# A graph network and mixture-of-experts kernel: the dispatched row also carries its normalised copy

**Trace summary.** How to read it: one execution, slowest core, us unless ns; L and a number is a source line. 1 busy time by engine, 2 the same in 40 slices (tenths; PEclk the granted TensorE clock), 3 DMA queues, 4 the chain that set the end, 5 groups by cost and what they waited for, 6 DMA issues and landing times. The chain is left out here.

```text
span 421.2 us, 7416 instructions
## 1 busy us (share of the span) xinstructions
PE 391.9 (93%) x2596; PEld 346.5 (82%) x2596; DVE 328.6 (78%) x1096; ACT 213.2 (51%) x424; POOL 209.1 (50%) x199
## 2 busy tenths in 40 slices
PE   7999999999999999999999999998999999999930
PEld 6888887877877878878888887998898999999930
DVE  5687978979879779779778757975987878787870
ACT  3544543634544444445444453665767575757630
POOL 2112453543534524523523412267778888378774
PEclk9999999999999999999999999999999999999985
DMA  7960433423324135113112015104231221221001
GB/s 232 345 234 2 130 123 100 121 76 108 112 69 121 52 106 145 52 50 93 44 53 60 17 50 150 43 9 133 59 90 32 59 75 52 74 61 52 4 19 32
DMA packets 50196, 36.23 MB, mean 86 GB/s; under 512 B 4644, under 2 KB 44554, under 8 KB 50160
## 3 DMA queue, kind: packets, MB, share of 16 engines
q1 hardware_dynamic: 39216, 25.98, 20.9%
q0 software_dynamic: 4608, 6.64, 4.9%
q10 hardware_dynamic: 6336, 3.15, 2.7%
HBM read 19.52 MB, written 19.17 MB: 92 GB/s over the span
## 5 line engine op out<-in xcount | busy, mean ns | idle before, releaser
L422 POOL DMA_INDIRECT out<-y,res_row x80 | 97.8, 1223 | 31.4 <-issue 23.8
L375 POOL DMA_INDIRECT slots<-row,slot_no x64 | 65.4, 1022 | 66.3 <-DVE slot_no L731 45.0
L514 ACT ACTIVATE hid<-bank,b_t 128x512 f32<-128x512 f32 (+1 forms) x100 | 56.9, 608 | 43.1 <-PE bank L899 42.6
L1075 PE MATMUL bank<-w_sb,hid 128*128 128x128 f32 x640 | 75.3, 275 | 0.0
L1075 PEld LDWEIGHTS bank<-w_sb,hid 128*128 128x128 f32 x640 | 73.3, 192 | 0.0
L471 ACT ACTIVATE h_h<-bank 128x512 fp32r<-128x512 f32 x64 | 38.3, 599 | 57.1 <-PE bank L899 57.1
L348 POOL TENSOR_TENSOR rstd<-ve,minus_half 128x4 f32<-128x4 f32 x16 | 16.6, 1034 | 75.0 <-DVE ve L611 75.0
L895 PE MATMUL bank<-ah_h,gw_h 128*128 128x512 f32 x128 | 53.1, 415 | 0.3 <-DVE h_l L642 0.3
L899 PE MATMUL bank<-ah_l,gw_h 128*128 128x512 f32 x128 | 50.3, 393 | 0.0
L896 PE MATMUL bank<-ah_h,gw_l 128*128 128x512 f32 x128 | 50.0, 391 | 0.0
L642 DVE SCALAR_TENSOR_TENSOR h_l<-bank,h_h 128x512 fp32r<-128x512 f32 x64 | 43.6, 683 | 2.9 <-ACT h_h L471 2.5
(11 more groups left out here) (121 smaller groups left out, 858.6 us busy)
## 6 DMA issues: line engine op xcount, KB each, us to landing
slots<-no_row SPq DMA_DIRECT2D x4, 1320.0 KB, 8.6
row<-in_x SPq DMA_DIRECT2D x16, 256.0 KB, 3.1
out<-row SPq DMA_DIRECT2D x16, 256.0 KB, 3.3
taken<-slots SPq DMA_DIRECT2D x15, 264.0 KB, 3.1
xin<-in_x ACTq DMA_DIRECT2D x12, 256.0 KB, 2.9
w_in<-in_L_ffn_w SPq DMA_DIRECT2D x8, 256.0 KB, 4.5
w_sb<-in_L_ffn_w SPq DMA_DIRECT2D x8, 256.0 KB, 4.7
taken<-slots SPq DMA_DIRECT2D x10, 132.0 KB, 3.1
```

The costliest lines, as they stand in the source:

```text
L375: nc.gpsimd.indirect_dma_start(out=slots, out_offset=bass.IndirectOffsetOnAxis(slot_no[g % 2][:, j:j + 1], 0), in_=row[g % 2][:, j, :], in ...
L422: nc.gpsimd.indirect_dma_start(out=out_rows, out_offset=bass.IndirectOffsetOnAxis(res_row[n % YR][:, t:t + 1], 0), in_=y[n % YR][:, t, :], ...
L514: nc.scalar.activation(hid[:, k, cols], ps_h[k][:, cols], ACT.Relu, bias=b1_t[:, e * FC + k:e * FC + k + 1]).then_inc(hid_set, 1)
L1075: op = mm(ps_y[n % 2][:, t * P:(t + 1) * P], hid[:, k, t * P:(t + 1) * P], w2_sb[:, e, k, :], start=k == 0 and t == 0, stop=k == FC - 1 an ...
```

**Timings so far.**

| | before |
|---|---|
| median of 3 runs | 423.33 us (422.9 to 423.77) |
| profiled execution, its own time | 422.91 us |
| its span | 421.2 us |
| TensorE matmul busy | 391.9 us (93%) |
| VectorE busy | 328.6 us (78%) |
| ScalarE busy | 213.2 us (51%) |
| GpSimd busy | 209.1 us (50%) |
| moved by DMA | 36.23 MB, 86 GB/s mean |

**Reference program.**

```python
# x: (64, 128, 128); adj: (128, 128); E = 8 experts, F = 512
x = x + gnn(layernorm(x))            # three layers: adj^2 applied to h @ W (128 -> 256 -> 512 -> 128)
h = layernorm(x).reshape(T, 128)     # T = 8192 tokens
logits = h @ gate_w + gate_b
idx = argmax(softmax(logits)); prb = its probability
pos = running count of idx within its expert - 1;  kept = pos < C      # C = 1.25 * T / E = 1280
hmid = relu(buf[e] @ w1[e] + b1[e])  # buf: expert slots filled with the kept tokens
y = (hmid @ w2[e] + b2[e]) * prb * kept
y = nan_to_num(y, nan=0, posinf=1e4, neginf=-1e4)
return x + y
```

**Modification.** The row in a slot becomes 258 numbers: the residual, the normalised row, the probability and the token number. The second normalisation writes straight into that row, the gate and the expert blocks transpose from it, and the blocks' own normalisation is left out. The low part of the first expert matrices is computed by VectorE after the slot numbers and no more by GpSimd. The slots are cleared by two transfers issued by ScalarE; before it was four, issued by SyncE. All loads of x are issued by SyncE, the later ones after the residual of a group. Infinite values are found by a clamp and a combined minimum and maximum, three passes before the copy where there were four. GpSimd's drains among the results come after blocks 8 and 14; there was one, after block 10.

```diff
--- before.py
+++ after.py
@@ -32,12 +32,11 @@
 U32 = mybir.dt.uint32
 AX_X = mybir.AxisListType.X
 LN_EPS = 1e-5
-F32_MAX = 3.4028234663852886e38
 INF_TO = 10000.0
 CAPACITY_FACTOR = 1.25
 
 
-ROW_MEAN, ROW_RSTD, ROW_PROB, ROW_TOKEN, ROW = P, P + 1, P + 2, P + 3, P + 4
+ROW_XN, ROW_PROB, ROW_TOKEN, ROW = P, 2 * P, 2 * P + 1, 2 * P + 2
 
 
 def uses(g):
@@ -71,7 +70,7 @@
     TILES = [sum(nt for _, _, nt in pieces) for pieces in BLOCKS]
     RING = 6
     YR = 6
-    CLEARS = 4
+    CLEARS = 2
     NO_TOKEN = float(2 * T)
     DROP = float(1 << 20)
     assert W == 512 and NG % 2 == 0 and NG >= 12 and J2 == 4 and E % 2 == 0 and 4 <= E <= NG - 6 and (NT - HEAD) % 4 == 0 and BACK * W <= CAP - HEAD * P and CAP % P == 0 and E * CAP % (CLEARS * P * GB) == 0 and J1 == 2 and FC == 4 and HEADS <= RING - 2 and NB >= HEADS + 6
@@ -136,7 +135,8 @@
         row = [sb(f"row{i}", [P, GB, ROW]) for i in range(2)]
         stat2 = sb("stat2", [P, GB, 6])
         ve2 = sb("ve2", [P, GB])
-        xn2 = sb("xn2", [P, GB, D])
+        mv2 = sb("mv2", [P, GB, 2])
+        rstd2 = sb("rstd2", [P, GB])
         xn2_t = sb("xn2_t", [P, W])
         logit = sb("logit", [P, GB, E])
         top_logit = sb("top_logit", [P, GB])
@@ -160,15 +160,13 @@
         w2_sb = sb("w2_sb", [P, E, FC, P])
         b2_sb = sb("b2_sb", [P, E, P])
         taken = [sb(f"taken{i}", [P, 4, ROW]) for i in range(RING)]
-        xe = sb("xe", [P, 4, D])
         xe_h = sb("xe_h", [P, W], F32R)
         xe_l = sb("xe_l", [P, W], F32R)
         hid = sb("hid", [P, FC, W])
         y_bias = [sb(f"y_bias{i}", [P, 4, D]) for i in range(2)]
         y = [sb(f"y{i}", [P, 4, D]) for i in range(YR)]
         y_bad = sb("y_bad", [P, 4, D])
-        y_pos = sb("y_pos", [P, 4, D])
-        y_neg = sb("y_neg", [P, 4, D])
+        y_cut = sb("y_cut", [P, 4, D])
         y_inf = sb("y_inf", [P, 4, D])
         res_row = [sb(f"res_row{i}", [P, 4], U32) for i in range(YR)]
 
@@ -212,11 +210,11 @@
         ln1_link, ln2_link, route_link, slot_link = sem("ln1_link"), sem("ln2_link"), sem("route_link"), sem("slot_link")
 
         w1_h_set, w1_l_set = sem("w1_h_set"), sem("w1_l_set")
-        xe_set, xt_done, xe_h_set, xe_l_set = sem("xe_set"), sem("xt_done"), sem("xe_h_set"), sem("xe_l_set")
+        xt_done, xe_h_set, xe_l_set = sem("xt_done"), sem("xe_h_set"), sem("xe_l_set")
         hid_done, hid_set = sem("hid_done"), sem("hid_set")
         y_done, y_read, y_set, res_set = sem("y_done"), [sem(f"y_read{i}") for i in range(2)], sem("y_set"), sem("res_set")
 
-        y_neg_set, y_inf_set, y_fixed = sem("y_neg_set"), sem("y_inf_set"), sem("y_fixed")
+        y_cut_set, y_inf_set, y_fixed = sem("y_cut_set"), sem("y_inf_set"), sem("y_fixed")
 
         block = ctx.enter_context(nc.Block())
 
@@ -272,22 +270,11 @@
             sp.dma_start(gate_bb[:, :], gate_b.partition_broadcast(P)).then_inc(small_in, 16)
             sp.dma_start(b1_in[:, :], b1.rearrange("e (c p) -> (e c) p", p=P)).then_inc(small_in, 16)
 
-            def clear_slots(part, parts):
-
-                rows = E * CAP // parts
-                dst = slots[part * rows:(part + 1) * rows, :]
-                sp.dma_start(dst.rearrange("(p n g) c -> p n (g c)", p=P, g=GB),
-                             no_row[:, :, :].rearrange("p g c -> p (g c)").unsqueeze(1)
-                             .to_broadcast([P, rows // (P * GB), GB * ROW])).then_inc(slots_clear, 16)
-
             sp.wait_ge(xn_set, GB)
             load_x(2)
-            sp.wait_ge(no_row_set, 2)
-            clear_slots(0, CLEARS)
+            load_row(1)
             sp.wait_ge(xn_set, 2 * GB)
             load_x(3)
-            for part in range(1, CLEARS):
-                clear_slots(part, CLEARS)
 
             def load_taken(n):
                 for e, t0, at, nt in spans(n):
@@ -295,10 +282,9 @@
                     sp.dma_start(taken[n % RING][:, at:at + nt, :], src).then_inc(taken_in[n % RING], 16)
 
             def group(g):
-                if g < NG - 1:
-
-                    if g > 0:
-                        sp.wait_ge(scattered[(g + 1) % 2], 16 * GB * uses(g - 1))
+                if 0 < g < NG - 1:
+
+                    sp.wait_ge(scattered[(g + 1) % 2], 16 * GB * uses(g - 1))
                     if g == NG - BACK:
 
                         sp.wait_ge(scattered[(g - 2) % 2], 16 * GB * uses(g - 2))
@@ -309,6 +295,10 @@
                             load_taken(n)
 
                 sp.wait_ge(x1_set, g + 1)
+                if g + 4 < NG:
+
+                    sp.wait_ge(xn_set, GB * (g + 3))
+                    load_x(g + 4)
                 dst = out_rows[g * W:(g + 1) * W, :].rearrange("(b n) d -> n b d", b=GB)
                 sp.dma_start(dst, row[g % 2][:, :, 0:D]).then_inc(x1_out[g % 2], 16)
                 if g == 1:
@@ -379,13 +369,7 @@
 
             def power2(g):
                 pool.wait_ge(ve2_set, g + 1)
-                nc.gpsimd.tensor_tensor(row[g % 2][:, :, ROW_RSTD], ve2[:, :], minus_half[:, :], ALU.pow
-                                        ).then_inc(rstd2_set, 1)
-
-            def w1_low(e):
-                pool.wait_ge(w1_h_set, e + 1)
-                nc.gpsimd.tensor_tensor(w1_l[:, e, :], w1_in[e % 2][:, :], w1_h[:, e, :].bitcast(F32), ALU.subtract
-                                        ).then_inc(w1_l_set, 1)
+                nc.gpsimd.tensor_tensor(rstd2[:, :], ve2[:, :], minus_half[:, :], ALU.pow).then_inc(rstd2_set, 1)
 
             def heads_loaded():
 
@@ -395,8 +379,6 @@
             def step(i):
                 if i > 0:
                     power2(i - 1)
-                if 3 <= i < 3 + E:
-                    w1_low(i - 3)
                 if i + 3 < NG:
                     power1(i + 3)
                 if i in (8, 12):
@@ -426,7 +408,7 @@
 
             for n in range(NB):
                 results(n)
-                if n == 10:
+                if n in (8, 14):
                     nc.gpsimd.drain()
             for i in range(YR):
                 pool.wait_ge(res_out[i], results_before(NB - 1 - (NB - 1 - i) % YR) + 16 * TILES[NB - 1 - (NB - 1 - i) % YR])
@@ -437,17 +419,22 @@
             def high(dst, src, done):
                 nc.scalar.activation(dst, src, ACT.Copy).then_inc(done, 1)
 
-            def load_x(g):
-
-                act.wait_ge(xn_set, GB * g - GB)
-                src = x_rows[g * W:(g + 1) * W, :].rearrange("(b n) d -> n b d", b=GB)
-                act.dma_start(xin[g % 2][:, :, :], src).then_inc(x_in[g % 2], 16)
+            def clear_slots(part, parts):
+
+                rows = E * CAP // parts
+                dst = slots[part * rows:(part + 1) * rows, :]
+                act.dma_start(dst.rearrange("(p n g) c -> p n (g c)", p=P, g=GB),
+                              no_row[:, :, :].rearrange("p g c -> p (g c)").unsqueeze(1)
+                              .to_broadcast([P, rows // (P * GB), GB * ROW])).then_inc(slots_clear, 16)
 
             act.wait_ge(gw1_in, 16)
             high(gw1_h[:, :], gw1[:, :], w_high)
             act.wait_ge(at_done, 1)
             high(at_f[:, :], ps_f[:, 0:P], at_split)
             high(at_h[:, :], ps_f[:, 0:P], at_split)
+            act.wait_ge(no_row_set, 2)
+            for part in range(CLEARS):
+                clear_slots(part, CLEARS)
 
             def layer_a(g):
 
@@ -526,8 +513,6 @@
 
             def step(i):
                 first, last = i == 0, i == NG - 1
-                if not first and i + 3 < NG:
-                    load_x(i + 3)
                 layer_d(i, 0)
                 layer_d(i, 1)
                 if not first and not last:
@@ -669,18 +654,18 @@
                 dve.wait_ge(ln2_link, 3 * g + 1)
                 v.tensor_copy(r[:, :, ROW_TOKEN], token_no[:, :])
                 for j in range(GB):
-                    op = v.bn_aggr(r[:, j, ROW_MEAN:ROW_MEAN + 2], stat2[:, j, :])
+                    op = v.bn_aggr(mv2[:, j, :], stat2[:, j, :])
                 op.then_inc(ln2_link, 1)
                 dve.wait_ge(ln2_link, 3 * g + 2)
-                v.tensor_scalar(ve2[:, :], r[:, :, ROW_RSTD], LN_EPS, None, ALU.add).then_inc(ve2_set, 1)
+                v.tensor_scalar(ve2[:, :], mv2[:, :, 1], LN_EPS, None, ALU.add).then_inc(ve2_set, 1)
                 v.tensor_scalar(token_no[:, :], token_no[:, :], float(W), None, ALU.add).then_inc(ln2_link, 1)
 
             def ln2_apply(g):
                 r = row[g % 2]
                 dve.wait_ge(rstd2_set, g + 1)
                 for j in range(GB):
-                    v.tensor_scalar(xn2[:, j, :], r[:, j, 0:D], r[:, j, ROW_MEAN:ROW_MEAN + 1],
-                                    r[:, j, ROW_RSTD:ROW_RSTD + 1], ALU.subtract, ALU.mult).then_inc(xn2_set, 1)
+                    v.tensor_scalar(r[:, j, ROW_XN:ROW_XN + D], r[:, j, 0:D], mv2[:, j, 0:1], rstd2[:, j:j + 1],
+                                    ALU.subtract, ALU.mult).then_inc(xn2_set, 1)
 
             def over_experts(a):
                 return a.unsqueeze(2).to_broadcast([P, GB, E])
```

(42 more changed lines are left out.)

**Effect.** New time over old: 1.0084, so slower.

The changed kernel takes 427.0 us (median of five runs, 425.6 to 428.95) against 423.33 us before (five runs, 422.9 to 423.8): a ratio of 1.0084, 95% interval 1.006 to 1.0108, so about 3.6 us slower. The profiled executions have spans of 423.9 us after and 421.2 us before; the profiled one of the changed kernel is the fastest of its five (425.6 us), so its trace holds 2.7 of the 3.6 us. VectorE lost 24.9 us of busy time (328.6 to 303.7) and GpSimd 24.6 us (209.1 to 184.5), and 49.75 MB are moved instead of 36.23.

A forecast was written before the change was run, and what follows sets the result against it. The prediction took TensorE to bound the kernel almost everywhere (391.9 of 421.2 us busy). Its terms, -6.2 - 0.8 + 2 + 0.5 + 0.5 = -4.0 us, gave 419.3 us, range 413 to 425.

The forecast's parts named there:

- the x load's arrival: In all steps: x load behind row load and scatter's end, there at 116.0 for a reader at 116.70; 0.5 us added.
- The main gain: Eight steps with GpSimd's weight subtraction: moving it to VectorE shortens the normalisation beside it, 8 x (1.88 - 1.11) = 6.2 us off.
- The start: At the start: the clear writes about twice the bytes from ScalarE's queue, and loads land later beside it; 2 us added.
- The small gains: Second normalisation (22.6 us of VectorE) and one clamping pass go; TensorE waits only 1.3 us for the former; 0.8 us off.
- The end: GpSimd's chain of scatters: second drain four blocks later, less time to catch up, fewer VectorE passes beside it; 0.5 us added.
- The rival: Twelve steps: wider scattered rows finish later, x load misses its reader by about 0.7 us more; about 427 us; slower 0.14.

**Why the prediction was wrong.**

**Outcome.** The forecast was 419.3 us (413 to 425), a gain of about 1%; measured were 427.0 us, 0.8% slower. The main cause is that the loads of x now arrive after VectorE wants them. With nothing but the issue of the later loads put back to ScalarE at the start of the step, the changed kernel took 418.18 us instead of 427.0, a ratio of 0.9896 to before instead of 1.0084. That is 7.9 us from this one edit.

**The failed step: the x load's arrival.** The forecast took the issue and landing from the narrow-row trace, found the load in place at 116.0 against a reader at 116.70 or 0.7 us earlier, and charged 0.5 us for all steps. It measured about 7.9 us. In each step the order is: the scatter two groups back lands, the row load goes out, then the x load. The landing that the forecast assumed, 3.3 us, was about right (3.4 us); the issue was not. It took the x load to go out 3.5 us after the residual began (112.7, with the residual of that step at 109.16). In steps 3 to 10, the eight steps with a subtraction, it went out 3.8 to 4.9 us after the residual, 4.3 on average, because the row load ahead of it waited for the wide scatter to land. With narrow rows and the same order the average was 3.7 us. The sums of x began 7.25 to 8.4 us after the residual in these steps, where 6.8 us is their time when nothing holds them. TensorE waited for `chosen` for almost the same times, 7.1 us in these steps, so VectorE had no slack in front of it. The forecast had itself computed an arrival without margin (116.0 against 116.0) and charged almost nothing for it. A load that reaches its reader with zero margin has to be charged with the spread of its landing and with everything that the same change adds ahead of it.

**Neither part alone.** The kernel before, with the subtraction moved to VectorE and the x loads made late but its rows narrow, took 419.49 us and had steps of 15.83 us; the changed kernel with early x loads had 15.67 us; late loads and wide rows together had 16.53 us. How the width acts is read from the traces of the two kernels with late loads, over steps 3 to 10. In both, GpSimd ends the issue of the step's last scatter 1.7 us after the residual (in one step 2.45 us, again in both). With wide rows the row load goes out 1.98 us behind that on average, with narrow rows 1.44 us: 0.54 us, which is the landing of the wider scatter. The sums of x begin 7.66 and 6.99 us after the residual, 0.67 us apart, and the steps differ by 0.70 us. The x load's own landing has a median of 3.4 us against 3.1; why it is longer was not isolated.

**The main gain was right.** Moving the subtraction off GpSimd was to give 8 x (1.88 - 1.11) = 6.2 us. With the issue of both the clear and the x loads put back to where it was before, the changed kernel took 418.58 us with the subtraction on VectorE and 424.26 us with it on GpSimd: 5.7 us, steps of 15.67 against 16.42 us. In the changed kernel that gain was all eaten: 16.53 us a step, 0.13 us more than before. In the trace before, one of the four normalisations took up to 1.12 us where the median is 0.34 us. The Trainium skill, page SBUF — State Buffer, section "SBUF: two separate sides", says that GpSimd and some VectorE operations (those in a two-port mode, or with two SBUF inputs) use one shared pair of ports, that the operation which starts first holds it to its end, and that the other is blocked. The trace agrees in the times, though it does not show the mode of the normalisation: GpSimd's 1.28 us subtraction began at 113.02 and ended at 114.30, the normalisation began at 113.28, and it came out 0.77 us longer.

**The start was half sized.** The forecast charged 2 us for the doubled clear. By the third residual the shift was 5.2 us in the changed kernel, and 4.7 us with the x loads put back. The first residual was 4.2 us late. ScalarE's first copy of `ax` came 1.66 us later than before (9.74 against 8.08), of which about 1 us is the issue of the two clearing transfers: with the clear issued by SyncE the copy still came at 8.76. The rest comes with the 4.29 us for which VectorE waits for the x of group 3, a load that landed 15.1 us after its issue. Moving the clear only moved the loss. With the wide clear issued by SyncE and early x loads, the third residual was 5.4 us later than in the kernel before, because of the x of group 4; with half of the clear issued a step later, 5.3 us, because the first scatter waits for it. With the narrow clear and late x loads it was 0.5 us late. So the cost goes with the 10.3 MB wherever they were issued, and not with one queue: the changed kernel's DMA runs at 405 to 417 GB/s from 12 to 36 us, where the kernel before had fallen to 131 GB/s by 28 to 32 us. The narrow clear issued by ScalarE was not run. The Trainium skill, page DMA: Bandwidth & Descriptors, section "Queues, rings and completion order", states that a DMA engine takes turns between queues packet by packet; the trace agrees so far that the load of x for group 3 landed at 29.4 us, while the clear of the other queue, issued ahead of it, ran to 38.7 us. No run here shows the turns themselves, and that page's rule does not say why the load took 15.1 us.

**The small gains.** From the last residual to the last matmul's end the changed kernel is 1.8 us shorter (134.2 against 136.0), where 0.8 us had been put down for the dropped normalisation of the expert blocks (the forecast calls it the second one) and a clamping pass; TensorE's 1.3 us wait for that normalisation is gone, and the rest was not isolated. The end was to cost 0.5 us more because of the later drain, and became 2.6 us shorter: the scatters run to 11.2 us after the last matmul instead of 12.5, and from the last one to the end of the span is 3.6 us instead of 4.8. With the old rows, clamping and drain but the subtraction and x loads moved, it was 12.5 and 4.8 us again. So it belongs to the rows, the clamping or the drains; which of them was not tried. The scatters to the output took 1.06 us each on average instead of 1.22 us, with 1.22 us again in that kernel. Of GpSimd's two drains, now after blocks 8 and 14, the second cost less: 2.96 us of idle time, against 5.43 us at the first.

**The rival came true.** The strongest way to a slower kernel was named: wider rows finish later and the load misses its reader by about 0.7 us in twelve steps, 427 us. The mechanism is what was measured: waits of 0.15 to 1.48 us in ten steps, 0.7 us on average, and 7.9 us in all. It was given too little weight, 0.14 for any slower outcome. That the total of 427 us also fitted is in part luck: the start cost about 3 us more than the forecast's term, and the expert blocks and the end about 4 us less than theirs.

**What to carry to other kernels.**

When a change shortens the path to a reader and in the same edit moves that reader's load behind another transfer, lay both times against the same mark of the step, and treat a margin of a few tenths of a microsecond as a loss in every step. Issue a prefetch from where it waits only for its own buffer. Widening a record in DRAM was paid twice here: in the clear at the start, and in the scatters that hold back buffer reloads. (The expert blocks' loads landed in 3.8 us instead of 3.1, but nothing waited for them.) Before doing it to spare an engine, check that this engine bounds that stage.

**What the runs showed of the hardware.**

A single long wait lowered TensorE's granted clock for some microseconds. In the changed kernel with the wide clear issued by SyncE and the x loads late, TensorE waited 4.9 us for `chosen` (39.6 to 44.5 us), and the granted clock went from 2.4 to 1.2 GHz (1.00 and 0.50 in the rows) while it idled, staying there past its next work (windows: span in us, its length, busy PE, PEclk, DMA share, GB/s):

```profile
40.00:42.00 2.00, 0.00 (x0) 0.99 0.10 29
42.00:44.00 2.00, 0.00 (x0) 0.50 0.00 0
44.00:46.00 2.00, 1.47 (x8) 0.50 0.00 0
46.00:48.00 2.00, 2.00 (x7) 0.50 0.00 0
48.00:50.00 2.00, 2.00 (x17) 0.80 0.19 66
50.00:52.00 2.00, 2.00 (x12) 1.00 0.37 132
```

That step took 22.46 us (29.48 to 51.94) with a wait of 4.9 us; the same step without such a wait takes 15.7 us. So the wait cost 6.8 us, about 1.9 us more than itself. A wait of 2.8 us, in the changed kernel with the issue of both the clear and the x loads put back, did the same in smaller measure: the clock fell after TensorE had started again, to 0.50 from 44 to 46 us, and the step took 20.03 us. A wait of 2.7 us, with half of the clear issued a step later, ended at 54.5 us; the clock was 1.00 until 56 us and 0.50 from 58 to 60 us, and the step took 19.83 us. The 2.2 us wait at the start of the changed kernel, and its longest for `chosen`, 1.6 us, left no such mark: the clock was 1.00 from 30 to 42 us and from 158 to 170 us.

Issuing a large transfer is not free for the engine that issues it. Three clears of 2.6 MB held SyncE for 6.05 us, and two of 5.2 MB held ScalarE for 2.19 us. In the kernel before, three clears of 1.3 MB held SyncE for 2.69 us, and the row load behind them took 3.03 us to issue; the same load takes 0.37 us to issue in a step.
